# Feature crosses in fp32 and split fp32r: two factors moved to PSUM, more columns split, GpSimd's share of the subtractions enlarged

## The diff under test

Layer 0's product and that of unit (1, 1) now read their factor from PSUM (`near`), where ACT copies `base` and `hid` to. The split begins with tile 1 instead of tile 2, and the columns split in a block go from 9472 to 11776. The low parts are written over the products in SBUF, in a ring of three, so a product now waits until PE has used up the split part of the unit three before (`prod_used`). GpSimd takes the first 1792 columns of the low parts of (1, 0) and (1, 3) (`far_low`), and none of layer 0. Blocks 0 and 1 multiply their half-turn pairs as 16 fp32 rows without the stack (`pairs`), and layer 0 of block 1 goes into `out1[1]`. The opening loads and multiplies its tiles in smaller steps, and `base` is loaded ahead of `rot`.

```diff
+DIRECT = 2
+NEAR_POS = FULL_STEP.index((1, 1))
+COPY_BASE_AT = NEAR_POS
+COPY_HID_AT = L0_POS
-SPLIT_FROM = 2
-SPLIT_COLS = {(0, 0): 3 * BANK, (1, 0): 4 * BANK, (1, 1): 4 * BANK, (1, 2): 4 * BANK, (1, 3): 7 * BANK // 2}
+SPLIT_FROM = 1
+NS = NT - SPLIT_FROM
+SPLIT_COLS = {(0, 0): 4 * BANK, (1, 0): 5 * BANK, (1, 1): 9 * BANK // 2, (1, 2): 9 * BANK // 2, (1, 3): 5 * BANK}
+FAR_COLS = {(1, 0): 7 * BANK // 2, (1, 3): 7 * BANK // 2}
+NEAR = (1, 1)
...
+def is_far(c, x):
+    return x in FAR_COLS and c + (x == (1, NHT - 1)) < NB - 1
...
+        prods = sb("prods", [P, SRING * NT, N])
+        low = nc.alloc_sbuf_tensor_at("low", [P, SRING * NT, N], f32r, offset=prods_at)
...
-        far_prod = spare[:, :, :].rearrange("p h n -> p (h n)")
+        near = spare[:, :, :].rearrange("p h n -> p (h n)").rearrange("p (t n) -> p t n", t=1)
+        pair_rows = [[hid[1][0:HALFTURN, 2 * k + i, :] for i in range(2)] for k in range(DIRECT)]
...
+        def layer0_acc(c):
+            return out1[1] if c == 0 else out0
...
+            def load_pairs(k):
+                sp.wait_ge(store_done[k], 32)
+                for i in range(2):
+                    sp.dma_start(pair_rows[k][i], xs[k, HALFTURN * i:HALFTURN * (i + 1), :]).then_inc(pairs_loaded[k], 16)
...
             load_base(0, None)
-            load_rots(0, None)
-            load_turn(0, None)
+            load_rot(0, 0, 0, first_loaded)
+            load_rot(0, 0, NT - 1, head_loaded[0])
+            load_pairs(0)
+            load_rot(0, 0, 1, tail_loaded[0])
+            load_rot(0, 0, 2, tail_loaded[0])
             store(1, None)
+            load_pairs(1)
             load_rots(1, None)
-            load_turn(1, None)
-            copy_stack(0, None)
             load_base(1, None)
             store(2, None)
             load_turn(2, None)
-            copy_stack(1, None)
             spread_hidden(0, None)
...
-            def low0(k, slot, sslot):
-                pool.wait_ge(hi0_ready, k + 1)
-                nc.gpsimd.tensor_tensor(prod_lo[slot][:, N:N + BANK], split_prod[sslot][:, 1, 0:BANK],
-                                        prod_hi[slot][:, N:N + BANK].bitcast(fp32),
-                                        ALU.subtract).then_inc(lo0_ready, 1)
+            def far_low(k, slot, sslot, x):
+                c = slice(0, FAR_COLS[x])
+                pool.wait_ge(far_hi_ready, fars(k, x))
+                nc.gpsimd.tensor_tensor(low_prod[sslot][:, c], split_prod[sslot][:, c],
+                                        prod_hi[slot][:, c].bitcast(fp32), ALU.subtract).then_inc(far_lo_ready, 1)
...
             def step(c, j):
-                if c + 1 < NB:
-                    low0(at(c + 1, j), *slots(c, L0_POS))
+                if c > 0 and is_far(c - 1, (1, NHT - 1)):
+                    far_low(at(c, j) - 1, *slots(c - 1, US - 1), (1, NHT - 1))
+                if is_far(c, (1, 0)):
+                    far_low(at(c, j), *slots(c, 1), (1, 0))
                 if c + 4 < NB:
                     gather(c + 4, j)
...
             def room(index):
-                wait(dve, whole_used, index - RING + 1)
-                wait(dve, lo_ready, index - SRING + 1)
+                wait(dve, prod_used, index - SRING + 1)
...
+            def layer0_product(sslot, c, j):
                 k, r, nth = at(c, j), c % ROTS, nth_of(c, j, ROTS)
+                dve.wait_ge(near_ready, 2 * k - 1)
...
+                product(sslot, near, rot[r])
+            def low_part(index, slot, sslot, x, far):
+                c = slice(FAR_COLS[x] if far else 0, SPLIT_COLS[x])
                 dve.wait_ge(hi_ready, index + 1)
...
+                    elif x == NEAR and order is FULL_STEP:
+                        dve.wait_ge(near_ready, 2 * k + 2)
+                        product(sslot, near, rot[c % ROTS])
...
+            def pairs(k, acc, start):
+                pe.wait_ge(pairs_made, k + 1)
+                for h in range(HALVES):
+                    c = slice(h * BANK, (h + 1) * BANK)
+                    nc.tensor.matmul(acc[:, c], w_turn[0:HALFTURN, :], pair_rows[k][0][:, c], start=start, stop=False)
...
+            def high_part(index, slot, sslot, x, far=False):
                 act.wait_ge(prod_ready, index + 1)
                 wait(act, prod_used, index - RING + 1)
+                first = FAR_COLS[x] if far else 0
+                if far:
+                    nc.scalar.copy(prod_hi[slot][:, 0:first], split_prod[sslot][:, 0:first]).then_inc(far_hi_ready, 1)
+                c = slice(first, SPLIT_COLS[x])
+                nc.scalar.copy(prod_hi[slot][:, c], split_prod[sslot][:, c]).then_inc(hi_ready, 1)
...
+            def copy_base(k):
+                act.wait_ge(base_loaded, (k + 1) * 16)
+                wait(act, prod_ready, unit_index(k - 2, NEAR_POS) + 1)
+                nc.scalar.copy(near[:, 0, :], base[:, 0, :]).then_inc(near_ready, 1)
+            def copy_hid(k, b, nth):
+                h = NEAR[1]
+                act.wait_ge(hid_loaded[b][h], nth * HID_DMAS[h] * 16)
+                act.wait_ge(prod_ready, unit_index(k, L0_POS) + 1)
+                nc.scalar.copy(near[:, 0, :], hid[b][:, h, :]).then_inc(near_ready, 1)
```

More of the change, by code:

```diff
@@ L76, in nth_of, with fars @@
     return c // ring + 1 if j is None else j * (BODY // ring) + (c // ring + 1)
+def is_far(c, x):
+    return x in FAR_COLS and c + (x == (1, NHT - 1)) < NB - 1
+def fars(k, x):
+    return 2 * k + (1 if x == (1, 0) else 2)
 def slots(c, pos):
@@ L116, in build_tower @@
         hid = [sb(f"hid{b}", [P, NHT, N]) for b in range(2)]
[L118 to L124, removed]
+        prods_at = nc.sbuf_base
+        prods = sb("prods", [P, SRING * NT, N])
+        low = nc.alloc_sbuf_tensor_at("low", [P, SRING * NT, N], f32r, offset=prods_at)
+        prod = [prods[:, NT * u:NT * (u + 1), :] for u in range(SRING)]
+        split_prod = [prods[:, NT * u + SPLIT_FROM:NT * (u + 1), :].rearrange("p t n -> p (t n)") for u in range(SRING)]
+        low_prod = [low[:, NT * u + SPLIT_FROM:NT * (u + 1), :].rearrange("p t n -> p (t n)") for u in range(SRING)]
+        prod_hi = [sb(f"prod_hi{u}", [P, NS * N], f32r) for u in range(RING)]
         turn_a = [sb(f"turn_a{b}", [P, CN]) for b in range(2)]
@@ L138, in build_tower @@
         w0_sb = sb("w0_sb", [P, NT, O])
+        w1_at = nc.sbuf_base
+        w1_sb = sb("w1_sb", [P, NHT, NT, O])
+        w1_low = nc.alloc_sbuf_tensor_at("w1_low", [P, NHT, NT, O], f32r, offset=w1_at)
         half_sb = sb("half_sb", [P, 1])
-        w1_sb = sb("w1_sb", [P, NHT, NT, O])
         w0_hi = sb("w0_hi", [P, 1, split_tiles(0), O], f32r)
@@ L191, in build_tower @@
         base_loaded = sem("base_loaded")
+        near_ready = sem("near_ready")
+        first_loaded = sem("first_loaded")
         head_loaded = [sem(f"head_loaded{b}") for b in range(ROTS)]
@@ L194, in build_tower @@
         whole_used = sem("whole_used")
+        pairs_loaded = [sem(f"pairs_loaded{k}") for k in range(DIRECT)]
+        pairs_made = sem("pairs_made")
         turn_loaded = [sem(f"turn_loaded{b}") for b in range(2)]
@@ L205, in build_tower @@
         lo_ready = sem("lo_ready")
-        hi0_ready = sem("hi0_ready")
-        lo0_ready = sem("lo0_ready")
+        far_hi_ready = sem("far_hi_ready")
+        far_lo_ready = sem("far_lo_ready")
         prod_used = sem("prod_used")
@@ L273, in load_turn, with load_rot @@
                              xs[k, HALFTURN:F, :].rearrange("m (c n) -> (m c) n", n=CN)).then_inc(turn_loaded[b], 16)
-            def load_rot(k, r, t, loaded):
+            def load_rot(k, r, t, done):
                 first = xs[k, R * t:F, :]
                 src = bass.AP(tensor=first.tensor, offset=first.offset, ap=[[N, F], [N, R], [1, N]])
-                sp.dma_start(rot[r][:, t, :], src).then_inc(loaded[r], 16)
+                sp.dma_start(rot[r][:, t, :], src).then_inc(done, 16)
             def load_base(c, j):
                 k, b, nth = at(c, j), c % 2, nth_of(c, j, 2)
-                done = 1 if j is None and c == 1 else unit_index(k - 2, L0_POS) + 1
-                work_out(sp, done, nth * 32)
-                wait(sp, prod_ready, done)
+                work_out(sp, 2 * k - 3, nth * 32)
+                if j is None and c == 1:
+                    sp.wait_ge(prod_ready, 1)
+                elif not (j is None and c == 0):
+                    sp.wait_ge(near_ready, 2 * k - 3)
                 sp.wait_ge(store_done[b], nth * 32)
@@ L296, in load_rots @@
                 sp.wait_ge(store_done[b], nth * 32)
[L297 to L300, removed]
+                for t in range(NT):
+                    load_rot(k, r, t, (head_loaded, tail_loaded)[t // 2][r])
             def spread_hidden(c, j):
@@ L321, in copy_stack @@
                 k, b = at(c, j), c % 2
-                work_out(sp, k + 1, k)
-                sp.wait_ge(turn_lo_ready, k + 1)
-                wait(sp, stack_used, k)
+                work_out(sp, k - DIRECT + 1, k - DIRECT)
```

(129 more changed lines are left out.)

54 lines of the change are left out of this document (16 added, 38 removed).

## The program it belongs to

```python
e = stack([tbl_f[ids[:, f]] for f in range(32)], axis=1)      # (1024, 32, 64)
def cin_layer(h, x0, W, b):
    z = einsum('bhd,bmd->bhmd', h, x0).reshape(B, H * M, 64)  # all pairs of fields
    return relu(einsum('bcd,oc->bod', z, W) + b[None, :, None])
out0 = cin_layer(e, e, W0, b0)               # 1024 pairs -> 128 channels
next_hidden, direct0 = out0[:, :64], out0[:, 64:]
direct1 = cin_layer(next_hidden, e, W1, b1)  # 2048 pairs -> 128 channels
z = sum(concatenate([direct0, direct1], axis=1), axis=-1)
h = relu(concatenate([z, dense_ctx], axis=1) @ W_top1 + b_top1)
y = relu(h @ W_top2 + b_top2) @ W_top3
```

## Baseline

| | |
|---|---|
| median of 3 runs | 2124.14 us (2123.9 to 2127.14) |
| the profiled execution | 2123.47 us, span 2121.7 us |
| PE busy | 2081.0 us (98%) |
| DVE busy | 2048.3 us (97%) |
| ACT busy | 1357.7 us (64%) |
| POOL busy | 1168.1 us (55%) |
| granted TensorE clock | 0.997 |

### Its profile

How to read it: one execution, slowest core, us unless ns; L and a number is a source line. 1 busy time by engine, 2 the same in 40 slices (tenths; PEclk the granted TensorE clock), 3 DMA queues, 4 the chain that set the end, 5 groups by cost and what they waited for, 6 DMA issues and landing times.

```text
span 2121.7 us, 24999 instructions
## 1 busy us (share of the span) xinstructions
PE 2081.0 (98%) x6664; PEld 1240.8 (58%) x6664; DVE 2048.3 (97%) x908; ACT 1357.7 (64%) x4753; POOL 1168.1 (55%) x389
## 2 busy tenths in 40 slices
PE   2999999999999999999999999999999999999999
PEld 1566566566566566566556556556556556665654
DVE  3999999999999999999999999999999999999992
ACT  2567666667666666666666666666667667667664
POOL 4555755655655745745754755655655745755210
PEclk8999999999999999999999999999999999999999
DMA  6787677677677677677677677676676676676640
GB/s 191 188 198 166 167 187 160 166 188 156 169 188 154 170 188 156 169 187 156 170 188 155 169 190 151 172 190 149 174 189 149 173 190 150 172 192 150 162 93 1
DMA packets 165076, 351.80 MB, mean 166 GB/s; under 512 B 24737, under 2 KB 86433, under 8 KB 164866
## 3 DMA queue, kind: packets, MB, share of 16 engines
q1 hardware_dynamic: 156802, 342.61, 68.1%
q0 software_dynamic: 8192, 8.40, 1.5%
HBM read 187.34 MB, written 12.59 MB: 94 GB/s over the span
## 4 chain that ended last, share of the span: by engine, by line
PE 98%; DMA 1%; ACT 0%; SPq 0%; DVE 0%; POOL 0%; issue 0%; POOLq 0%
PE out L565 95%; PE out L629 1%; PE out L676 1%; DMA rot<-xs 0%; DMA stack<-turn_lo 0%; ACT out L746 0%; PE out L665 0%; PE out L679 0%; PE out L658 0%; PE spare L665 0%; PE spare L658 0%; POOL gathered L402 0%; DMA gathered<-table,idx_now 0%; DMA row_of_field<-field_row 0%; DMA xs<-gathered 0%
## 5 line engine op out<-in xcount | busy, mean ns | idle before, releaser
L565 PE MATMUL out<-prods,w_sb 128*128 128x512 f32 (+1 forms) x2816 | 1240.0, 585 | 24.0 <-DVE prods L473 23.9
L463 DVE TENSOR_TENSOR prods<-rot,hid 128x4096 f32<-128x4096 f32 x256 | 1133.3, 4427 | 8.3 <-DMA hid<-act 8.3
L565 PEld LDWEIGHTS out<-prods,w_sb 128*128 128x128 f32 x2816 | 530.5, 190 | 583.9 <-issue 547.9
L722 ACT CAST prod_hi<-prods 128x2048 fp32r<-128x2048 f32 (+1 forms) x256 | 472.7, 1846 | 600.6 <-PE out L565 595.7
L402 POOL DMA_INDIRECT gathered<-table,idx_now x256 | 778.7, 3042 | 69.0 <-issue 68.7
L410 POOL TENSOR_TENSOR prod_lo<-prods,prod_hi 128x512 fp32r<-128x512 f32 x64 | 372.9, 5827 | 781.7 <-ACT prod_hi L718 781.7
L489 DVE TENSOR_TENSOR prod_lo<-prods,prod_hi 128x2048 fp32r<-128x2048 f32 (+1 forms) x256 | 569.8, 2226 | 0.0
L565 PE MATMUL out<-prod_hi,w_hi 128*128 128x512 f32 (+1 forms) x1216 | 495.0, 484 | 0.0
L565 PE MATMUL out<-prod_lo,w_hi 128*128 128x512 f32 (+1 forms) x1216 | 380.8, 390 | 0.0
L565 PE MATMUL out<-prod_hi,w_lo 128*128 128x512 f32 (+1 forms) x1216 | 379.7, 389 | 0.0
L565 PEld LDWEIGHTS out<-prod_hi,w_hi 128*128 128x128 f32 x1216 | 225.4, 189 | 136.3 <-issue 106.9
(11 more groups left out here) (46 smaller groups left out, 367.8 us busy)
## 6 DMA issues: line engine op xcount, KB each, us to landing
rot<-xs SPq DMA_DIRECT2D x256, 512.0 KB, 6.4
hid<-act SPq DMA_DIRECT2D x128, 512.0 KB, 7.9
hid<-act SPq DMA_DIRECT2D x256, 256.0 KB, 7.7
base<-xs SPq DMA_DIRECT2D x64, 512.0 KB, 6.6
xs<-gathered SPq DMA_DIRECT2D x64, 128.0 KB, 6.1
stack<-turn_hi SPq DMA_DIRECT2D x128, 64.0 KB, 2.5
stack<-turn_lo SPq DMA_DIRECT2D x128, 64.0 KB, 2.5
gathered<-table,idx_now POOLq DMA_INDIRECT x256, 6.3
```

The costliest lines, as they stand in the source:

```text
L463: nc.vector.tensor_tensor(out_ap, tiles[:, :, :].rearrange("p (a t) n -> p a t n", a=2), factor.to_broadcast([P, NT, N]).rearrange("p (a t ...
L565: return nc.tensor.matmul(acc[:, at_col:at_col + z.shape[-1]], w, z, start=start, stop=stop)
L722: nc.scalar.copy(prod_hi[slot][:, c], split_prod[sslot].rearrange("p t n -> p (t n)")[:, c]).then_inc(hi_ready, 1)
```

## Measured

The edit hardly moved the run time (+0.44%).

The changed kernel takes 2133.68 us against 2123.89 us before: ratio 1.0044, 95% interval 1.0034 to 1.0055. It is slower, and the predicted gain of 50 us is missing. The profiled execution has a span of 2132.5 us (before 2121.7 us) at a granted clock of 0.995 (0.997).

A forecast was written before the change was run, and what follows sets the result against it. The prediction took DVE and PE as both full, so the smaller saving, PE's 0.7 us a block, sets the gain. 2124 − 44 (63 blocks) − 6 (opening) = 2074 us, between 2050 and 2112.

The forecast's parts named there:

- predicted gain of 50 us: Whole kernel: 44 us from 63 blocks plus 6 us from the opening, 2124 to 2074 us; chance of faster 0.84.
- a piece of some 4.4 us: GpSimd's subtraction of 1792 columns: estimated at 4.4 us, just the length of a DVE product of 4.42 us.
- the way to the other side: GpSimd's piece starts late, waits out the next product: about 2450 us; in part of the blocks 2130 to 2200; slower 0.13.
- PE's saving of 0.7 us a block: PE, each block: 4.5 more banks split, each 0.15 us cheaper, about 0.7 us less.
- the smaller of the two savings: Steady blocks: the block shortens only by the smaller of DVE's and PE's losses, PE's 0.7 us; 63 blocks give 44 us.
- 0.85 us and a little more predicted: DVE, each block: subtractions fall from 8960 to 8192 columns, 0.85 us; layer 0's three products made one save a little more.
- The part of the factor in PSUM: GpSimd's pieces stand still beside DVE products with all operands in SBUF; two products now have their factor in PSUM.
- 6 predicted: Opening: direct pair rows take the stack's transfers out before DVE's first hidden product at 51.79 us; counted as 6 us.

## Review

### Why the prediction was wrong

The prediction was 2074 us, faster; the kernel took 2133.68 us against 2123.89 us, slower by 0.44%.

**The main cause.** GpSimd's two subtractions of 1792 columns start 0.8 to 0.9 us after the DVE product beside which they were to be hidden, and end 0.5 to 0.7 us after it. DVE's next instruction has all its operands in SBUF and stands still until GpSimd has ended: the two DVE subtractions of 768 columns take 1.28 and 1.40 us instead of 0.87 us, 0.94 us in a block. That is all that DVE had been relieved of, so an ordinary block takes 31.89 us as before; that the two amounts are alike is chance, as far as the runs show. With GpSimd's pieces cut to 64 columns, the rest of these low parts left out and PE's passes kept, the block took 31.16 us and the kernel 2085.36 us (ratio to the kernel before 0.9823). So GpSimd's pieces as they lie cost 2133.68 − 2085.36, about 48 us.

**Why the pieces start late.** The prediction compared lengths (a piece of some 4.4 us, a product of 4.42 us); a late start it named only as the way to the other side, and it worked out no time at which a piece can start. That is the step that failed. The length was even better than estimated, 4.06 us. But the piece of (1, 0) waits for ACT's cast, the cast for a buffer that PE frees only after layer 0's fp32 part and the split part of (1, 3): PE 7.05, ACT 1.69, GpSimd 4.06 us and DVE's rest make 13.95 us from the end of the layer 0 product, where DVE alone has 13.0 us of work. With the piece of (1, 3) alone cut, its stall went and that of (1, 0) grew to 1.85 us: 2130.42 us, nothing won. With the piece of (1, 0) alone cut the kernel took 2097.2 us. The piece of (1, 3) starts late behind GpSimd's gathers: its high part was there 0.1 us before the product began, but the gather before it ended 0.9 us after that (in the block shown). With the piece of (1, 0) cut, the gathers end earlier and the start moved from 0.92 to 0.61 us after the product, held then by ACT's cast.

**What was right.** PE's saving of 0.7 us a block and the claim that the smaller of the two savings sets the gain: without GpSimd's pieces the block stopped at 31.16 us, PE's sum of 31.2 us (17 fp32 banks, 23 split ones and the stack), 0.73 us under the block before. The size of the gain was still overstated: even that kernel took 2085.36 us, 11 us more than predicted, and its eight blocks at the edges of the loop alone lost 11.6 us over its median block. DVE's own work fell by 0.94 us (0.85 us and a little more predicted). The part of the factor in PSUM was seen rightly too: with the factor of (1, 1) back in SBUF the kernel took 2356 us, as GpSimd's piece then stood still for the rest of that product.

**The other side.** The prediction gave the way to slower as GpSimd slipping past the product and standing still itself, with PE waiting, 2130 to 2200 us for a slip in part of the blocks. The time is in that range, but that is luck, as it came by another mechanism: the piece slips in nearly every block by only half a microsecond, and it is DVE that stands still, not GpSimd. Who started first goes on. The Trainium skill says this in "SBUF — State Buffer", section "SBUF: two separate sides": a DVE instruction with two SBUF inputs and a GpSimd instruction that reads SBUF share one port pair, whichever starts first has it for its whole length, and the other is blocked fully. The traces agree: in the median DVE's records end 0.81 and 0.83 us after GpSimd's two pieces, and with the factor of (1, 1) back in SBUF the piece, which then came second, took 7.48 us.

**Why slower and not equal.** The opening won 3.9 us (6 predicted; which of its edits gave them no run shows). The eight blocks at the loop's edges lost 10.6 us over the ordinary block: ACT has a gap of 5 us there, which DVE did not feel before (0.3 us at one edge), and now waits for eight times, 13.1 us in all, as by the timelines the gap begins 0.7 us later after the layer 0 product, the cast is larger and DVE comes back for it 0.5 us sooner. With the loop body unrolled to 18 blocks instead of 6, two long blocks were left of the eight, but those lost 6 us, as PE then had gaps of 2.5 and 2.0 us of its own at the edges, so the time fell by only 3.4 us (2130.32 us). The first block after the opening lost 2.7 us, and the end 3.0 us: from the last block's first product on GpSimd has no piece, DVE subtracts 12288 columns where it had 9728, and it needs 30.5 us to its last subtraction where it needed 27.9. Together, 10.6 + 2.7 + 3.0 − 3.9 us and 1.6 us back in small differences (0.8 of them long blocks of the kernel before) are the 10.8 us between the two spans. The prediction had no term for the edges or the end.

### What to carry to other kernels

When two engines exclude each other, a piece that "fits" beside an instruction must be placed by its start and end, not by its length: follow the chain that makes it ready, and look for what stands before it in its engine's queue. A stall that is shown on one instruction may be the slack of a longer chain, so that curing another stall of the same chain only moves it; cut one at a time and see whether the other grows. When both engines of a kernel are full, a gap on a third that cost nothing (here at the loop's edges) has to be priced again as soon as one of them is shortened.

### What the runs showed of the hardware

A DVE instruction that waits for GpSimd to leave SBUF is shown as a longer instruction, not as idle time: DVE counted as busy for 100 of 100 us while it lost 0.94 us a block. Such a loss shows only in the spread of durations of one shape (768 columns: 0.87 us free, up to 4.74 us).

GpSimd's gathers can stand still for several DVE instructions in a row. In the kernels before and after one took 0.94 to 5.2 us. In the changed kernel 244 of the 256 took more than 1.1 us, and all but one of these ended 0.81 to 0.87 us after the end of a DVE instruction. With GpSimd's piece of (1, 0) shortened, so that the gathers began sooner, some took 14.2 to 15.0 us, past the boundaries between four DVE instructions: 9 and 2 of 256 in the two kernels with a piece of 64 columns in (1, 0), and 20 with 1280 columns, where a full piece came late behind each and the kernel took 2284 us. Why these missed the boundaries that others use was not settled.

At each of the eight edges of the loop ACT does nothing for 4.5 to 6.7 us (4.4 to 5.1 in the kernel before). The Trainium skill, "Runtime: NRT & Kernel Launch", section "Instruction fetch mechanics", says that a taken branch whose target is not in the fetched window must wait for a fetch. The trace agrees as to the place, at the eight edges, and it shows more: in each of the eight gaps, of the kernel before too, lies one 8 KB packet of a queue that the profile calls `instruction`, for example at 371.94 us in the gap from 368.60 to 373.63 us; it ends 1.0 to 1.4 us before the cast starts. That is what a fetch would leave, though no run took the fetch away to show that it is the cause. With a body of 18 blocks another such queue, with packets of 16 KB, works all through the loop, where in the changed kernel it has none between 362 and 1934 us, and PE gets gaps at the edges:

```profile
q8 instruction: 14, 0.23, 0.0%
q8 instruction: 61, 1.00, 0.2%
```

The first line is of the page of the changed kernel, the second of that with the longer body (packets, MB, share). That this queue is PE's is inferred from the two.
